# Perceiver layer: rows of the last attention moved into the place of stream A's heads, unit splits and norms reordered

### What is the reference?

```python
x = x + cross_attention(layernorm(x), ctx, mask)      # 16 heads, 257 keys
x = x + self_attention(layernorm(x)) + bo             # 16 heads
z = layernorm(x)                                       # third part
y = z + causal_attention(rmsnorm(z, n1)) @ o_w.T
r = rmsnorm(y, n2)
x = x + y + silu(r @ up.T) @ down.T * w(r)             # w: from a softmax over 8 gate logits, top 2
```

### What was edited?

The layer rows of stream B and the normed rows of stage 2 of stream A get buffers of their own (late_rows, late_normed), in the memory of heads_s, columns of stream A. All four tiles of stage 2 of A are normed before attention(1, 1); layer_rows(1, t) is done for t = 3 before it and for t = 0 to 2 after its softmax groups. The end of the attention on VectorE has a list of its own (last_drain). On TensorE tiles 2 and 3 are transposed before the second piece of the projection, and the gate logits run in one piece. The splits of units 10 and 11 (ScalarE and GpSimd), the bias rows of stream B and the adds of stream A's rows take other places in their lists. The norms of stream B's rows in the feed-forward loop stand at j = 2 to 5, two of which stood behind the second half's tiles.

```diff
--- before.py
+++ after.py
@@ -169,7 +169,9 @@
 
         ident = sb("ident", [P, P])
         raw = sb("raw", [P, KC, D])
-        heads_s = split_pair("heads_s", [P, KC, NB * SEQ])
+        with ExitStack() as heads_scope:
+            heads_s = split_pair("heads_s", [P, KC, NB * SEQ], heads_scope)
+        late_rows, late_normed = sb("late_rows", [P, KC, NB * SEQ]), sb("late_normed", [P, KC, NB * SEQ])
         unit_s = [split_pair(f"unit{i}", [P, KC, D]) for i in range(RING)]
         res = sb("res", [P, TILES, D])
         gate_raw = sb("gate_raw", [P, KC, NE])
@@ -247,7 +249,7 @@
         xh = [sb(f"xh{i}", [P, D]) for i in range(2)]
         q_rt = [sb(f"q_rt{i}", [P, HALF]) for i in range(2)]
         logits = q_rt[0][0:NE, :]
-        y = v_tok
+        y = [v_tok[0][:], late_rows[:, :, 0:D]]
 
         passed_pool, passed_dve, passed_sp = sem("passed_pool"), sem("passed_dve"), sem("passed_sp")
         passed_pe = sem("passed_pe")
@@ -342,7 +344,9 @@
 
         def rows_of(stage, s, t):
 
-            if t >= 2 and stage < 2:
+            if stage == 2:
+                return v_tok[1][:, t, :] if s else late_normed[:, t, 0:D]
+            if t >= 2:
                 return v_tok[s][:, t, :]
             return xh[t % 2][:]
 
@@ -606,8 +610,6 @@
             low_unit(4, (0,))
             diagonal(1)
             low_unit(4, (1,))
-            for t in range(HT):
-                add_bias(1, t)
             diagonal(2)
             diagonal(3)
             low_unit(5, (0,))
@@ -616,6 +618,8 @@
             low_unit(5, (1,))
             power(1, 0, 2)
             power(1, 0, 3)
+            for t in range(HT):
+                add_bias(1, t)
             for n in range(4, 8):
                 diagonal(n)
             low_unit(6)
@@ -637,19 +641,23 @@
             low_unit(9, (1,))
             power(2, 0, 2)
             power(2, 0, 3)
+            add_y(0, 0)
             diagonal(12)
-            add_y(0, 0)
             add_y(0, 1)
+            add_y(0, 2)
             diagonal(13)
-            add_y(0, 2)
+            low_unit(10, (0,))
+            diagonal(14)
+            low_unit(10, (1,))
+            diagonal(15)
+            low_unit(11, (0,))
+            power(2, 1, 0)
+            power(2, 1, 1)
+            low_unit(11, (1,))
+            power(2, 1, 2)
+            power(2, 1, 3)
+            low_unit(12)
             add_y(0, 3)
-            diagonal(14)
-            diagonal(15)
-            low_unit(10)
-            for t in range(HT):
-                power(2, 1, t)
-            low_unit(11)
-            low_unit(12)
             for t in range(HT):
                 add_y(1, t)
             for u in range(13, LOADS):
@@ -765,6 +773,8 @@
                 first_n = 4 * ATTENTIONS.index((layer, s))
                 for m in range(KC):
                     copy_keys(layer, s, m)
+                    if m == 3 and (layer, s) == (1, 1):
+                        high_unit(10, (0,))
                     if m >= 1:
                         exp(first_n + m - 1)
                     if m >= 3:
@@ -916,14 +926,15 @@
             high_tile(2, 0, 0)
             high_tile(2, 0, 1)
             high_attend(1, 1, 1)
+            high_unit(10, (1,))
             exp(15)
             high_attend(1, 1, 2)
             high_tile(2, 0, 2)
             high_tile(2, 0, 3)
-            high_unit(10, (0,))
+            high_unit(11, (0,))
             high_attend(1, 1, 3)
-            high_unit(10, (1,))
             copy_logits(0)
+            high_unit(11, (1,))
 
             for s in range(HALVES):
                 base = 9 + FFN_UNITS * s
@@ -933,8 +944,6 @@
                             tanh(s, j)
                         if j > 8 * f:
                             high_h(s, j - 1)
-                        if j == 0 and s == 0:
-                            high_unit(base + 2)
                         if j == 1 and s == 0:
                             top_exps(s)
                         if j == 2:
@@ -1073,13 +1082,13 @@
 
                 use, row = ("x", stage, s, t), HT * s + t
                 i = TILE_AT[use]
-                if t < 2 and i >= HT:
-                    before = ("x", *((stage, 0) if s else (stage - 1, 1)), t if stage < 2 else t + 2)
-                    if stage == 2 and s == 0:
-                        before = ("x", 1, 1, t)
-                    dve.wait_ge(*tr_full(before))
-                elif t >= 2 and stage == 2:
-                    dve.wait_ge(*tr_full(("x", 2, s, t - 2)))
+                if stage == 2 and s == 0:
+                    for tile in range(HT):
+                        dve.wait_ge(*proj_full(("wo", 2, 0, tile)))
+                elif stage == 2:
+                    dve.wait_ge(at_full, GROUPS)
+                elif t < 2 and i >= HT:
+                    dve.wait_ge(*tr_full(("x", *((stage, 0) if s else (stage - 1, 1)), t)))
                 dve.wait_ge(root_ready, i + 1)
                 mean, to = r_mean_var[:, row, 0:1], rows_of(stage, s, t)
                 if stage == 0:
@@ -1154,26 +1163,33 @@
                 for m in range(KC - 1):
                     softmax(layer, s, m)
                     softmax_end(layer, s, m)
+                    if (layer, s) == (1, 1):
+                        layer_rows(1, m)
                 low_attend(layer, s, 0)
 
             def drain(layer, s, stage, nxt_s):
 
                 low_tile(stage, nxt_s, 0)
                 softmax(layer, s, 3)
-                if stage == 2:
-                    low_attend(layer, s, 1)
                 low_tile(stage, nxt_s, 1)
-                if stage == 2:
-                    normed(stage, nxt_s, 2)
                 softmax_end(layer, s, 3)
-                if stage < 2:
-                    low_attend(layer, s, 1)
-                else:
-                    normed(stage, nxt_s, 3)
+                low_attend(layer, s, 1)
                 low_attend(layer, s, 2)
                 low_tile(stage, nxt_s, 2)
                 low_tile(stage, nxt_s, 3)
                 low_attend(layer, s, 3)
+
+            def last_drain():
+
+                softmax(1, 1, 3)
+                low_tile(2, 0, 0)
+                low_attend(1, 1, 1)
+                low_tile(2, 0, 1)
+                softmax_end(1, 1, 3)
+                low_tile(2, 0, 2)
+                low_tile(2, 0, 3)
+                low_attend(1, 1, 2)
+                low_attend(1, 1, 3)
 
             def gate_top(s):
 
@@ -1353,12 +1369,11 @@
                 layer_rows(0, t)
             for t in range(HT):
                 add_rows(2, 0, t)
-            normed(2, 0, 0)
-            normed(2, 0, 1)
+            for t in range(HT):
+                normed(2, 0, t)
+            layer_rows(1, 3)
             attention(1, 1)
-            drain(1, 1, 2, 0)
-            for t in range(HT):
-                layer_rows(1, t)
+            last_drain()
             add_rows(2, 1, 0)
             add_rows(2, 1, 1)
             add_rows(2, 1, 2)
@@ -1374,13 +1389,11 @@
                             low_h(s, j - 1)
                         if j == 1 and s == 0:
                             gate_weight(0)
-                        if j in (2, 3) and s == 0:
+                        if j in (2, 3, 4, 5) and s == 0:
                             normed(2, 1, j - 2)
                     if f == 1 and s == 0:
                         low_tile(2, 1, 0)
-                        normed(2, 1, 2)
                         low_tile(2, 1, 1)
-                        normed(2, 1, 3)
                         low_tile(2, 1, 2)
                         low_tile(2, 1, 3)
                         gate_top(1)
@@ -1760,15 +1773,14 @@
             project(2, 1, 0, (0,))
             project(2, 1, 1, (0,))
             attend_of(1, 1, 2)
+            transpose_rows(2, 0, 2)
+            transpose_rows(2, 0, 3)
             project(2, 1, 0, (1,))
             project(2, 1, 1, (1,))
-            transpose_rows(2, 0, 2)
-            transpose_rows(2, 0, 3)
+            gate_logits(0)
+            attend_of(1, 1, 3)
             project(2, 1, 0, (2,))
             project(2, 1, 1, (2,))
-            gate_logits(0, (0, 1))
-            attend_of(1, 1, 3)
-            gate_logits(0, (2, 3))
             project(2, 1, 0, (3,))
             project(2, 1, 1, (3,))
             project(2, 1, 2)
```

### What did one profiled run look like?

One profiled execution on the slowest core, in us unless ns is written; L12 is line 12 of the kernel. 1 busy time (PEld: TensorE's weight loads), 2 busy tenths in 40 slices (PEclk: granted clock), 3 DMA queues, 4 the chain that ended last, 5 costly groups with the idle time before them and its releaser, 6 DMA issues.

```text
span 844.8 us, 18445 instructions
## 1 busy us (share of the span) xinstructions
PE 811.8 (96%) x7414; PEld 643.9 (76%) x7414; DVE 419.1 (50%) x920; ACT 319.4 (38%) x676; POOL 363.3 (43%) x268
## 2 busy tenths in 40 slices
PE   5989899999999999999999999999997999999998
PEld 4867677777777777777787778877875778888886
DVE  5533444444444444445847366566586743635151
ACT  4213333333333333344335335264352343426140
POOL 2521744444444444436547334543364573344420
PEclk9999999999999999999999999999997999999999
DMA  8203111111111111122211010300101231243201
GB/s 282 75 4 92 48 48 47 47 47 47 47 47 47 47 47 47 47 81 87 93 49 51 16 35 2 100 26 26 50 2 50 74 117 59 100 149 101 100 1 50
DMA packets 21918, 52.42 MB, mean 62 GB/s; under 512 B 3057, under 2 KB 9329, under 8 KB 21745
## 3 DMA queue, kind: packets, MB, share of 16 engines
q1 hardware_dynamic: 21872, 51.79, 18.8%
HBM read 49.61 MB, written 2.16 MB: 61 GB/s over the span
## 4 chain that ended last, share of the span: by engine, by line
PE 86%; DVE 7%; DMA 2%; POOL 2%; issue 1%; ACT 1%; SPq 1%; POOLq 0%; DVEq 0%; ACTq 0%
PE proj L133 21%; PE proj L135 20%; PE proj L134 20%; PE quad L133 4%; PE quad L135 4%; PE quad L134 4%; PE quad L1489 2%; PE quad L1440 2%; PE quad L1553 2%; PE tr L1472 2%; PE quad L1472 2%; PE quad L1563 1%; DMA mask_raw<-in_mask 1%; PE tr L1517 1%; DMA res<-in_ctx_main 1%
## 5 line engine op out<-in xcount | busy, mean ns | idle before, releaser
L499 POOL TENSOR_TENSOR unit_lo<-raw,unit_hi 128x1024 fp32r<-128x1024 f32 x50 | 123.5, 2479 | 117.9 <-ACT unit_hi L720 117.3
L133 PE MATMUL proj<-unit_hi 128*128 128x512 f32 x384 | 158.1, 412 | 4.7 <-DVE unit_lo L1245 2.4
L135 PE MATMUL proj<-unit_hi,unit_lo 128*128 128x512 f32 x384 | 151.4, 394 | 0.0
L134 PE MATMUL proj<-unit_lo,unit_hi 128*128 128x512 f32 x384 | 151.0, 393 | 0.0
L133 PE MATMUL proj<-xt_s_hi,unit_hi 128*128 128x512 f32 x256 | 101.5, 396 | 2.9 <-DVE pr_t L1213 2.9
L134 PE MATMUL proj<-xt_s_lo,unit_hi 128*128 128x512 f32 x256 | 99.8, 390 | 0.0
L135 PE MATMUL proj<-xt_s_hi,unit_lo 128*128 128x512 f32 x256 | 99.6, 389 | 0.0
L133 PEld LDWEIGHTS proj<-unit_hi 128*128 128x128 f32 x384 | 72.8, 190 | 31.6 <-issue 14.8
L135 PEld LDWEIGHTS proj<-unit_hi,unit_lo 128*128 128x128 f32 x384 | 72.8, 190 | 16.2
L134 PEld LDWEIGHTS proj<-unit_lo,unit_hi 128*128 128x128 f32 x384 | 73.1, 190 | 13.4
L682 ACT ACTIVATE probs<-probs,exp_bias 128x257 f32<-128x257 f32 x128 | 63.5, 500 | 30.8 <-DVE exp_bias L988 30.8
(11 more groups left out here) (186 smaller groups left out, 1516.4 us busy)
## 6 DMA issues: line engine op xcount, KB each, us to landing
raw<-in_units SPq DMA_DIRECT2D x50, 512.0 KB, 3.7
res<-in_ctx_main SPq DMA_DIRECT2D x16, 768.0 KB, 4.4
x_raw<-in_x SPq DMA_DIRECT2D x8, 256.0 KB, 5.0
v_last_now<-vlast_scratch SPq DMA_DIRECT2D x64, 32.0 KB, 1.8
res<-in_x SPq DMA_DIRECT2D x2, 1024.0 KB, 6.1
out<-res SPq DMA_DIRECT2D x8, 256.0 KB, 3.4
mask_raw<-in_mask SPq DMA_DIRECT2D x16, 64.2 KB, 4.0
raw<-in_wq SPq DMA_DIRECT2D x1, 1024.0 KB, 9.7
```

What stands on the lines that cost most here:

```text
L133: pe.matmul(out, left[0], right[0], start=first, stop=False)
L134: pe.matmul(out, left[0], right[1], start=False, stop=False)
L135: return pe.matmul(out, left[1], right[0], start=False, stop=last)
L499: pool.tensor_tensor(lo[:, at, :], unit_raw[v], hi[:, at, :].bitcast(F32), ALU.subtract).then_inc(unit_ready, 1)
```

### What were the times without the change?

| | |
|---|---|
| median of three runs | 844.7 us |
| profiled execution: its time, its span | 846.56 us, 844.8 us |
| TensorE busy, mean granted clock | 811.8 us (96%), 0.988 |
| VectorE, ScalarE, GpSimd busy | 50%, 38%, 43% |
| chain that ended last | TensorE 86%, VectorE 7% |

### What did the forecast say?

The prediction took TensorE, busy 96% of the span, as the bound. It took 3.0 us of wait and 2.6 us of clock, together 5.6 us, from 844.7 us: 839.1 us, range 835.5 to 842.5.

### Did it help?

Faster: a run takes 1.1% less time than it did.

The kernel after takes 834.1 us (median of 4 runs, 834.04 to 835.7), the kernel before in the same comparison 845.06 us (4 runs, 842.73 to 846.44): a ratio of 0.9889, 95% interval 0.9863 to 0.9915, or 11.0 us less by the medians.

What follows compares the result with a forecast made beforehand.

Steps and rivals of the forecast that it cites:

- The moved bias rows and splits are off the path: Stream B's bias rows and the unit splits, in their new places: claimed off the path, nothing counted for them.
- two terms: The moved bias rows and the moved unit splits, both claimed off the path and given no gain.
- The early layer rows of stream B take the 3.0 us wait away: Before stream B's first add_rows: four layer_rows (3.96 us) done during the attention, so TensorE's 3.0 us wait goes.
- 2.6 us of clock go with the wait: After the stream B wait: granted clock 0.74 over 10 us, about 2.6 us lost, claimed to go too.
- The wait for a normed tile turns into a wait for the gate logits, no gain: End of attention: 2.1 us tile wait goes, new 2 to 3 us wait and clock dip come; no gain.
- Four norms in place of two in the up loop, counted as nothing: First feed-forward gate, 2.9 us wait: four norms instead of two, but unit splits moved ahead; nothing counted.
- the forecast's other side: Up loop: GpSimd's adds slow four norms to 2.9 us, VectorE 6 us further behind; 849 us; slower by over 0.5%: 0.05.
- The forecast's 5.6 us for the drain: End of the attention: the 3.0 us wait for stream B's rows plus 2.6 us of clock, claimed saved together.
- The first of its zeros: Stream B's moved bias rows: claimed off the path, no gain counted.
- the second: First feed-forward part: moved splits claimed off the path, four norms instead of two; nothing counted.

### Why the prediction fell short

**The main cause, and what the runs showed.** The kernel got 11.0 us faster because GpSimd's elementwise work was moved away from places where it held up VectorE or GpSimd's own copies on TensorE's path, and because falls of TensorE's clock behind the waits went with it. Moving the bias adds of stream B alone, in the kernel before, took it from 843.5 to 838.5 us (ratio 0.996, interval 0.9938 to 0.9983; 0.994 by the medians). Moving the bias adds and the splits of units 10 and 11, with the adds and powers around them, but with no new buffer and no other order of VectorE and TensorE at the end of the attention, took it from 841.7 to 835.2 us (ratio 0.9915, interval 0.9893 to 0.9938), most of the whole change's 0.9889 (0.9863 to 0.9915). What is left is small against these intervals. The early norms of stream A's tiles have a part in it: with two of them put back, the kernel after took 836.75 instead of 834.1 us, but that is their price in the new order only, and the new buffers and the new order were not measured alone.

By TensorE's marks the part that two executions of the kernel before have in common is 2.6 us for the bias adds, 2.1 us in the first up products and, at full clock, 2.7 us in the end of the attention: about 7.5 us. The rest is clock, 2.7 us in one of these executions and 5.6 us in the other.

**"The moved bias rows and splits are off the path": this step failed, and it is the largest.** It set two terms to zero. The bias adds kept GpSimd 5.49 us in front of a pt_diag copy that TensorE needed, and stretched a VectorE product beside them from 0.69 to 1.44 us; TensorE waited 1.8 us for the copy and 1.0 us for VectorE. When they were moved, the stretch of the self attentions fell to 208.5 us, from 212.7 us in one execution of the kernel before and 211.1 us in another. The two waits stood in the trace, but the forecast's list of waits began at 590 us, some 130 us behind them. The earlier splits of units 10 and 11, with the adds and powers around them, are worth 2.8 us in the first up products: 25.6 to 22.8 us with two norms in that loop, and 26.3 to 23.5 us with four; with them put back in the kernel after TensorE waited 3.3 us there for silu.

**"The early layer rows of stream B take the 3.0 us wait away": they do, but it would have gone without them.** With the four layer rows put back behind the attention, the kernel after took 833.6 us, no slower than 834.1. The forecast read 3.96 us for four operations as their own time. By the durations three of them took 0.54 us and one 2.6 us, the one beside GpSimd's 2.4 us split of unit 10. With the split done earlier the four take 1.91 us and TensorE waits 1.0 us. With the splits put back and the rows left early there is no such wait either. Only with rows and splits both back did the 3.96 and the 3.0 us return, at 839.6 us. Either move alone suffices.

A page of the Trainium skill bears on this: SBUF — State Buffer, in Who interferes with whom, says that VectorE and GpSimd share a pair of ports as an exclusive lock, that tensor_scalar can enter a 2-port mode, in which the one of the two that comes second is blocked for the other's whole instruction, and that a VectorE operation with two inputs in SBUF contends with a GpSimd instruction that reads SBUF. The durations agree: one tensor_scalar of 2.6 us, beside a split of 2.4 us, among three of 0.54, and no slowing of the four when the split is not there.

**"2.6 us of clock go with the wait": right in kind, not a fixed sum.** At full clock the drain of the kernel before (the end of its last attention, up to the first up product) takes 27.8 us; it showed 31.9 us in one execution and 30.5 us in another with the same waits, so 4.1 and 2.7 us were clock, and with the bias adds moved the waits of 3.0 and 2.2 us passed at a granted clock of 1.00. The kernel after had waits of 1.5 us at most in the drain and no fall in its profiled execution, and its runs lie within 1.7 us of each other; those of before, in the same comparison, within 3.7 us.

**"The wait for a normed tile turns into a wait for the gate logits, no gain": about right.** Without the 3.0 us, the waits of the drain were 3.1 us in sum at full clock (2.2, 0.5, 0.4) and are 3.4 us after (1.5, 1.0, 0.7, 0.2). The new wait was 1.5 us where 2 to 3 were forecast, and the clock stayed at 1.00 where a dip was forecast.

**"Four norms in place of two in the up loop, counted as nothing": they cost 0.7 us,** 22.8 to 23.5 us with the splits early and 25.6 to 26.3 us with the splits late. Single norms are as dear as the forecast's other side feared, 0.75, 2.88, 1.78 and 1.78 us. TensorE's wait there is still only 1.1 us instead of 2.9, since units 10 and 11 are split before this loop; unit 12 is still split in it, beside the norm of 2.88 us.

The forecast's 5.6 us for the drain compare with 6.8 us measured in one execution of the kernel before and 5.4 us in the other: the size is right, though both moves that could bring the 3.0 us were made and only one was counted. The first of its zeros was 4.1 or 2.6 us, the second 2.1 us with the norms. Why the same wait brings the clock down in one execution and not in the next was not tried.

### What carries over to other kernels?

An operation that takes 2.6 us where its equals take 0.54 may be held up by another engine, as here: look at what runs beside it before its place is changed, since moving either of the two may be enough. Work on GpSimd that looks off the path can be on it when it stands ahead of a copy that TensorE needs (1.8 us here) or beside a VectorE operation on the path (1.0 us here), so ask for TensorE's waits over the whole stretch that a diff touches. And count the clock behind a wait as a range, not as a number: here the same waits in the drain cost 0 to 4.1 us of clock.

### What did the runs show of the hardware that was not expected?

TensorE's granted clock did not follow from its waits alone. In the kernel before, waits of 2.1 and 3.0 us were followed by the lower of its two levels (1.2 against 2.4 GHz; matmuls 0.43 us apart and not 0.23), for 4.1 us of loss in one execution and 2.7 us in another; with the same waits, and only GpSimd's bias adds some 180 us earlier moved, there was none in the profiled execution, and that kernel's nine runs still spread over 5.3 us.
